# Four conv/attention layers on four images: front halves that overlap, and an attention output with pixels on the partitions

## The chip, the cores and the metric

One Trainium2 chip, one core of it. The metric is the device time of one execution of the whole program in microseconds (us), as the median of several runs. Five engines run their own instruction lists, each in the order in which it is written: TensorE (PE in the profile), VectorE (DVE), ScalarE (ACT), GpSimd (POOL) and SyncE (SP, which only issues transfers here). They meet through semaphores: an engine that waits holds up everything behind the waiting instruction in its own list.

## The reference

Four images of 128 channels x 32 x 32 pixels pass four layers one after the other; all numbers are float32.

```python
# layer 0: attention in 8x8 windows, 8 heads, then an MLP
qkv = layernorm(win) @ in_w.T + in_b
o = softmax(q k^T / sqrt(dh)) v;  win = win + o @ out_w.T + out_b
y = y + silu(layernorm(y) @ fc1_w.T + fc1_b) @ fc2_w.T + fc2_b
# layer 1: two deformable convolutions with batch norm and leaky ReLU
h = bn_lrelu(dcn(x, w_off1, b_off1, w1, b1, k=1))   # 128 -> 64 channels, 1 tap
h = bn_lrelu(dcn(h, w_off2, b_off2, w2, b2, k=3))   # 64 -> 128 channels, 9 taps
x = x + h                     # dcn samples its input at computed places, bilinearly
# layer 2: group norm, then attention over all 1024 pixels
scores = einsum('bcm,bcn->bmn', q, k) * C ** -0.5
x = x + einsum('bmn,bcn->bcm', softmax(scores), v)
# layer 3: criss-cross attention (each pixel with its row and its column)
return gamma * out + x
```

## The kernel before

Each image goes through these stages, and the names are used below:

- **front**: layer 0 and the first 1x1 convolution. PE transposes the image (`pixel_major`, L1185), DVE and ACT normalise it, PE transposes it back (`channel_major`, L1193) and makes q and k (L1216, L1217), v (L1227) and the window scores in four groups (`scores_of`, L1242). For each group DVE subtracts the row maximum (`shift_of`, L919 and L921), ACT takes the exponential (L602), PE transposes (L1254) and multiplies (L1274); MLP (L1312, L1320); the 1x1 convolution L1330 ends the front.
- **middle**: SP writes the result four times into a table in HBM (L444), POOL gathers 8 x 128 table rows (L521), DVE blends them into `h1`, SP writes `h1` into a second table, PE computes the 27 offset planes of the 9 taps (L1338, L1348, L1356), and DVE turns them into row numbers (`sampling`, L850).
- **gather run**: 8 tiles x 9 taps = 72 indirect gathers on POOL (L533) into two slots; behind them per tile DVE blends (L999, L1003, L1008), PE transposes (L1372) and, per two tiles, convolves (L1384).
- **attention** of layer 2: q, k and v (L1407, L1417); then 8 tiles of 128 query pixels, each with scores of 128 x 1024 (L1428), the negated maximum on DVE (L1050, L1052), the exponential on ACT (L713), the division by its sum on DVE (`pa` times `rden`, L1067), 8 transposes in two halves (L1450) with a copy by ACT after each half (L727), and per two tiles the product with v (L1457, 256 wide). This gives channels on the partitions; DVE adds it to the image (`x4`, L1057).
- **criss-cross** of layer 3 (L1468 to L1534), and the output.

The eight PSUM banks are split: banks 0 to 3 for the front and the middle, bank 4 (`GB`) for the convolution behind the gathers, banks 5 to 7 (`YB`) for layers 2 and 3. Each engine has a generator per image, and a string of digits in `ORDERS` says whose next step comes (`weave`). `FILLS` says how many idle matmuls (L1179, a bf16 identity of 512 columns) PE runs at each place in front of a wait; they compute nothing. The front of image b starts on PE with this wait, which puts it behind both offset computations of the image before:

```python
                else:
                    pe.wait_ge(logits, at(logits, b - 1))
                    fill(b, 0)
                pe.wait_ge(x_loaded, at(x_loaded, b))
                pixel_major(b, 0, x0)
```

POOL's list is image after image: 8 gathers of the first table, 72 of the second, and so on. The first table of an image is written when its 1x1 convolution is in SBUF and the gathers of the image before from that table have landed.

## Time and profile before

| | |
|---|---|
| device time, median of 3 runs | 810.37 us (802.52 to 814.37) |
| the profiled execution: its device time, its span | 807.9 us, 806.1 us |
| PE busy / DVE / ACT / POOL | 635.3 / 474.1 / 282.2 / 345.9 us |
| PE idle matmuls (L1179) | 401, 106.4 us |
| mean granted TensorE clock | 0.859 of 2.4 GHz |

A busy share says how long an engine had an instruction in work, not how much of it was needed. In the rows below, a start time counts from the start of the span; "x16" merges 16 instructions; what stands in brackets is the idle time just before and what ended it. A float32 matmul shows as two instructions, a transpose as one.

### The profile page before, as it was taken

The numbers are of one execution on the slowest core, as the hardware profiler recorded it, in microseconds if no ns is written. First come the engines' busy times: TensorE is split into PE (matmuls) and PEld (weight loads), VectorE is DVE, ScalarE is ACT, GpSimd is POOL, SyncE is SP. The second block draws the span as 40 slices with busy tenths as digits, with TensorE's granted clock in tenths as the row PEclk, the third lists the DMA queues.
The fourth block names the chain that finished last, engine by engine and source line by source line (L and its number), as shares of the span: only waits on it lengthen the run. The fifth ranks groups of instructions, "written<-read, shape, count | busy, mean of one in ns | idle before, by whom it ended". The sixth has DMA issues, their size and how long they took to land.

```text
span 806.1 us, 10106 instructions
## 1 busy us (share of the span) xinstructions
PE 635.3 (79%) x3963; PEld 414.6 (51%) x3963; DVE 474.1 (59%) x978; ACT 282.2 (35%) x489; POOL 345.9 (43%) x370
## 2 busy tenths in 40 slices
PE   8687345686778879889799898997969787877875
PEld 4465213554544557666455666755445454544553
DVE  5533236777555799786668689675656548322314
ACT  3232223123235344346254343552522341232240
POOL 9000116777612677770317777503077775000000
PEclk9675766599588799999799899997999999799997
DMA  4000232333323233330423333204233332000000
GB/s 131 1 1 27 72 86 79 100 97 104 118 66 91 72 100 104 99 103 23 131 63 102 98 92 98 73 1 125 59 100 101 99 100 72 27 0 1 0 1 27
DMA packets 52118, 57.30 MB, mean 71 GB/s; under 512 B 39810, under 2 KB 40680, under 8 KB 51944
## 3 DMA queue, kind: packets, MB, share of 16 engines
q0 software_dynamic: 16224, 42.13, 17.6%
q1 hardware_dynamic: 35848, 14.55, 6.3%
q8 instruction: 31, 0.51, 0.3%
q14 instruction: 15, 0.12, 0.1%
HBM read 45.96 MB, written 10.69 MB: 70 GB/s over the span
## 4 chain that ended last, share of the span: by engine, by line
PE 32%; POOL 31%; issue 14%; DVE 13%; DMA 5%; ACT 4%; SPq 1%; POOLq 0%; DVEq 0%
POOL g2t L533 29%; PE ps L1179 4%; PE ps L1384 3%; PE ps L1457 3%; POOL k L521 2%; PE ps L1428 2%; PE ps L1312 2%; PE ps L1320 2%; PE ps L1407 2%; DVE g2t L999 2%; PE ps L1242 1%; PE ps L1480 1%; ACT paT L727 1%; PE ps L1450 1%; DMA table2b<-y 1%
## 5 line engine op out<-in xcount | busy, mean ns | idle before, releaser
L533 POOL DMA_INDIRECT g2t<-table2b,idx x144 | 146.9, 1020 | 81.4 <-issue 81.4
L533 POOL DMA_INDIRECT g2t<-table2a,idx x144 | 146.8, 1019 | 80.9 <-issue 61.6
L1179 PE MATMUL ps<-identb 128*128 128x512 bf16 x401 | 106.4, 399 | 7.7 <-DMA identb<-in_identb 2.5
L999 DVE TENSOR_TENSOR g2t<-g2t,w 128x1152 f32<-128x1152 f32 x64 | 84.0, 1354 | 38.9 <-DMA g2t<-table2b,idx 23.2
L521 POOL DMA_INDIRECT k<-table,idx x32 | 31.1, 972 | 169.2 <-DMA table<-y 160.7
L1457 PE MATMUL ps<-paT,va 128*128 128x256 f32 x256 | 68.1, 426 | 7.6 <-ACT paT L727 7.6
L1179 PEld LDWEIGHTS ps<-identb 128*128 128x128 bf16 x401 | 39.5, 102 | 57.7 <-issue 17.4
L1428 PE MATMUL ps<-ka,qa 128*128 128x512 f32 x128 | 64.6, 629 | 3.4 <-ACT pa L713 2.7
L1457 PEld LDWEIGHTS ps<-paT,va 128*128 128x128 f32 x256 | 53.5, 214 | 19.5 <-ACT paT L727 11.0
L1450 PE MATMUL ps<-wt,pa 128*128 128x128 f32 x256 | 42.4, 289 | 24.9 <-ACT paT L727 23.5
L1050 DVE TENSOR_REDUCE nmx<-ps 128x1 f32<-128x1024 f32 x32 | 39.1, 1221 | 36.0 <-PE ps L1428 36.0
L713 ACT ACTIVATE pa<-ps,nmx 128x1024 f32<-128x1024 f32 x32 | 35.6, 1114 | 69.8 <-DVE nmx L1052 69.7
L1384 PE MATMUL ps<-valT,wt 128*128 128x256 f32 (+1 forms) x160 | 51.6, 470 | 2.7 <-ACT valT L684 2.7
L1450 PEld LDWEIGHTS ps<-wt,pa 128*128 128x128 f32 x256 | 30.2, 146 | 39.4 <-ACT paT L727 27.9
L727 ACT COPY paT<-ps 128x512 f32<-128x512 f32 x64 | 37.3, 583 | 37.1 <-PE ps L1450 36.9
L679 ACT COPY valT<-ps 128x512 f32<-128x512 f32 x32 | 18.6, 583 | 85.3 <-PE ps L1372 85.3
L1003 DVE TENSOR_TENSOR half<-g2t 128x1152 f32<-128x1152 f32 x32 | 43.5, 1358 | 1.1
L1384 PEld LDWEIGHTS ps<-valT,wt 128*128 128x128 f32 (+1 forms) x160 | 33.9, 229 | 16.9 <-issue 7.7
L1242 PE MATMUL ps<-k,q 64*128 64x128 f32 x256 | 35.3, 340 | 7.4 <-DVE vb L408 4.8
L1372 PE MATMUL ps<-wt,val 128*128 128x128 f32 x128 | 21.5, 293 | 22.7 <-DVE val L1008 22.7
L1242 PEld LDWEIGHTS ps<-k,q 64*128 64x128 f32 x256 | 31.9, 238 | 12.2 <-issue 8.7
L1428 PEld LDWEIGHTS ps<-ka,qa 128*128 128x128 f32 x128 | 24.0, 204 | 23.6 <-issue 19.5
(229 smaller groups left out, 1050.1 us busy)
## 6 DMA issues: line engine op xcount, KB each, us to landing
table<-y SPq DMA_DIRECT2D x16, 256.0 KB, 3.7
g2t<-table2a,idx POOLq DMA_INDIRECT x144
g2t<-table2b,idx POOLq DMA_INDIRECT x144
x<-in_x SPq DMA_DIRECT2D x4, 512.0 KB, 3.5
table2a<-y SPq DMA_DIRECT2D x8, 256.0 KB, 3.7
table2b<-y SPq DMA_DIRECT2D x8, 256.0 KB, 3.7
out<-yo SPq DMA_DIRECT2D x4, 512.0 KB, 3.6
wt<-in_weights SPq DMA_DIRECT2D x1, 1218.5 KB, 6.2
```

Source lines behind the costliest of these rows:

```text
L521: g.indirect_dma_start(out=g1t[:, t, :], out_offset=None, in_=table1, in_offset=bass.IndirectOffsetOnAxis(ap=idx1[:, t, :], axis=0)).then_inc(
L533: g.indirect_dma_start(out=g2t[:, t % SLOTS, tap, :], out_offset=None, in_=table2[b % 2], in_offset=bass.IndirectOffsetOnAxis(ap=idx2[:, b ...
L727: sc.copy(paT[:, (m // 2) % 2, 4 * hf:4 * hf + 4, o:o + P], ps[:, YB + 2, :].rearrange("p (t k) -> p t k", k=P)).then_inc(a_pT_sb, 1)
L999: last = v.tensor_tensor(gv[:, part, :], gv[:, part, :], wv[:, part, :].to_broadcast([P, 2 * TAPS, CH]), ALU.mult)
L1003: v.tensor_tensor(half[:, :, :], g2t[:, s, :, 0:2 * CH], g2t[:, s, :, 2 * CH:], ALU.add).then_inc(slot_free, 1)
L1050: v.tensor_reduce(nmx[:, s:s + 1], banks(YB, 2), AX_X, ALU.max).then_inc(dve_own, 1)
L1179: mm(ps[:, bank, :].rearrange("p (n k) -> p n k", k=P), identb[:, :], identb[:, :].unsqueeze(1).to_broadcast([P, BANK // P, P]), start=Tru ...
L1242: last = mm(ps[:, jj, P * w:P * (w + 1)], q2[r, GW * g + w, :, :].rearrange("p e s -> p (e s)"), k2[r, GW * g + w, :, :].rearrange("p e s ...
L1384: last = mm(ps[:, GB, 0:2 * P], wcol("conv2", k * C, (k + 1) * C)[0:r, :], valT[0:r, k, :], start=(k == 0), stop=(k == TPAIRS - 1))
L1428: last = mm(ps[:, YB + hf, :], qa[:, P * m:P * (m + 1)], ka[:, half_of(hf)], start=True, stop=True)
L1450: last = tr(ps[:, YB + 2, P * t:P * (t + 1)], pa[:, m % 2, px], ident)
L1457: last = mm(ps[:, YB + 2, 0:2 * P], va[:, t, :], paT[:, q % 2, t, :], start=(t == 0), stop=(t == TILES - 1))
```

## The change

Five things change together.

1. The front of image b waits only for `x2` of the image before (the end of its MLP), no longer for its offsets. To make that possible its normalisation, q, k, v and scores stay in banks 0 and 1, the middle moves into banks 2 and 3, and `g1t` gets memory of its own instead of that of `k2`. From the transposed probabilities on (`probs_T`), the front still waits for the offsets of the image before.
2. For the first image the window scores alternate between banks 0, 1 and 5, 6, and the transposes between banks 2 and 7; for the last image the scores of layer 2 alternate between banks 5, 6 and 0, 1, and its transposes between 7 and 2.
3. The copies of k (two per half) go from DVE to ACT. One of two block copies in layer 3 goes from DVE to ACT.
4. In layer 2 the probabilities are no longer divided by their sum. The product is made per tile of 128 pixels with the transposed probabilities as the stationary operand and v moving (128 wide), so that pixels lie on the partitions; ACT divides the 128 x 128 result (`sc.mul` into `oq`), and PE transposes two tiles back for `x4`. The factor C ** -0.5 is folded into q, and the maximum is written negated, which drops L1052.
5. `ORDERS` and `FILLS` are new: 358 idle matmuls for 401. POOL's string is the same.

```diff
                 else:
-                    pe.wait_ge(logits, at(logits, b - 1))
+                    pe.wait_ge(x2_ready, at(x2_ready, b - 1))
                     fill(b, 0)
...
                 def probs_T(g, jj):
-                    if g or jj:
+                    if b and g + jj == 0:
+                        pe.wait_ge(logits, at(logits, b - 1))
...
-                    for e in range(2):
-                        last = v.tensor_scalar(k2[:, 8 * hf:8 * hf + 8, e, :],
+                    for e in range(2):
+                        last = sc.activation(k2[:, 8 * hf:8 * hf + 8, e, :],
+                                             ps[:, qk_bank(b, hf) + 1, :].rearrange("p (w s) -> p w s", s=S), ACT.Identity,
+                                             bias=(BK0, BK1)[e], scale=hb[:, e:e + 1])
...
-                    v.tensor_scalar(nmx[:, s:s + 1], nmx[:, s:s + 1], -C ** -0.5, None, ALU.mult).then_inc(a_max, 1)
...
-                    v.tensor_scalar(pa[:, s, :], pa[:, s, :], rden[:, s:s + 1], None, ALU.mult).then_inc(a_probs, 1)
...
+                    act.wait_ge(a_rden, at(a_rden, b, m + 1))
+                    act.wait_ge(a_o, at(a_o, b, m + 1))
+                    sc.mul(oq[:, m % 2, :], ao_at(b, m), rden[:, m % 2:m % 2 + 1]).then_inc(a_on, 1)
...
-                            last = mm(ps[:, YB + 2, 0:2 * P], va[:, t, :], paT[:, q % 2, t, :],
-                                      start=(t == 0), stop=(t == TILES - 1))
...
+                def a_out(m):
+                    pe.wait_ge(a_pT_sb, at(a_pT_sb, b, 2 * m + 2))
+                    if b == last_b and m:
+                        pe.wait_ge(a_on, at(a_on, b, m))
+                    for t in range(TILES):
+                        last = mm(ao_at(b, m), paT[:, m % 2, t, :], va[:, t, :], start=(t == 0), stop=(t == TILES - 1))
+                    last.then_inc(a_o, 1)
...
+                    a_probs_T(m, 0)
+                    yield
+                    a_probs_T(m, 1)
+                    yield
+                    if b == last_b and m and m % 2 == 0:
+                        a_out_T(m // 2 - 1)
+                        yield
+                    if b == last_b and m + 2 < TILES:
+                        a_scores_of(m + 2)
+                        yield
+                    a_out(m)
+                    yield
```

Three places of PE's list show how the new strings move the work. **First place, behind the 1x1 convolution of the first image.** Before, the middle of that image comes first and the second image's front (its transposes L1185 and L1193) after it:

```order
L1330 MATMUL ps<-conv_s,x 128x67 x8
L1338 MATMUL ps<-wt,y 64x128 x8
L1179 MATMUL ps<-identb 128x512 x3
L1348 MATMUL ps<-hrow,w_off 96x512
L1350 MATMUL ps<-hrow,w_off 96x512
L1348 MATMUL ps<-hrow,w_off 96x512
L1350 MATMUL ps<-hrow,w_off 96x512
L1356 MATMUL ps<-stack,shifted_off 128x27 x8
L1185 MATMUL ps<-wt,x 128x128 x8
L1193 MATMUL ps<-wt,xt 128x128 x4
```

In the changed kernel (its line numbers are its own: L1237 and L1246 are the transposes, L1273 and L1279 q and k, L1231 idle matmuls, L1293 v, L1412 to L1432 the middle):

```order
L1402 MATMUL ps<-conv_s,x 128x67 x4
L1237 MATMUL ps<-wt,x 128x128 x8
L1246 MATMUL ps<-wt,xt 128x128 x8
L1273 MATMUL ps<-xn,in_wg 128x512
L1279 MATMUL ps<-xn,in_wg 128x512
L1273 MATMUL ps<-xn,in_wg 128x512
L1279 MATMUL ps<-xn,in_wg 128x512
L1231 MATMUL ps<-identb 128x512 x24
L1412 MATMUL ps<-wt,y 64x128 x8
L1293 MATMUL ps<-in_wg,xn 128x128 x8
```

The second image's transposes, q and k now stand ahead of the first image's middle.

**Second place, around the 1x1 convolution of the third image**, which ends its front. Before, it stands behind most of the first image's criss-cross (L1490 to L1518) and behind the last tile of the second image's gather run (L1372, L1384):

```order
L1490 MATMUL ps<-ka,qa 32x32 x32
L1500 MATMUL ps<-ka,qa 32x32 x32
L1504 MATMUL ps<-hmask,identb 128x256
L1179 MATMUL ps<-identb 128x512 x5
L1372 MATMUL ps<-wt,val 128x128 x4
L1193 MATMUL ps<-wt,xt 128x128 x4
L1312 MATMUL ps<-xn,fc_g 128x512 x4
L1510 MATMUL ps<-lw,swb 128x256
L1320 MATMUL ps<-q,wt 128x512 x4
L1384 MATMUL ps<-valT,wt 128x256 x5
L1518 MATMUL ps<-wt,pa 128x128 x4
L1330 MATMUL ps<-conv_s,x 128x67 x8
```

In the changed kernel (L1448 is the transpose of a gathered tile, L1541 and L1551 the attention product and its transpose, L1402 the 1x1 convolution, L1588 the start of the criss-cross, L1237 the fourth image's front):

```order
L1541 MATMUL ps<-va,paT 128x128 x8
L1448 MATMUL ps<-wt,val 128x128 x4
L1551 MATMUL ps<-wt,oq 128x128 x2
L1231 MATMUL ps<-identb 128x512 x3
L1402 MATMUL ps<-conv_s,x 128x67 x4
L1231 MATMUL ps<-identb 128x512 x6
L1402 MATMUL ps<-conv_s,x 128x67 x4
L1588 MATMUL ps<-x,wqk 48x512 x2
L1601 MATMUL ps<-wt,x 128x128 x4
L1448 MATMUL ps<-wt,val 128x128 x4
L1237 MATMUL ps<-wt,x 128x128 x8
```

The 1x1 convolution now stands behind the seventh gathered tile and ahead of the eighth (the second L1448) and of the whole criss-cross.

**Third place, two tiles of the last image's attention.** Before:

```order
L1428 MATMUL ps<-ka,qa 128x512 x2
L1179 MATMUL ps<-identb 128x512 x11
L1450 MATMUL ps<-wt,pa 128x128 x8
L1428 MATMUL ps<-ka,qa 128x512 x2
L1450 MATMUL ps<-wt,pa 128x128 x8
L1457 MATMUL ps<-paT,va 128x256 x8
```

In the changed kernel (L1515 scores, L1533 transposes, L1541 the product, L1551 the transpose back):

```order
L1515 MATMUL ps<-ka,qa 128x512 x2
L1541 MATMUL ps<-va,paT 128x128 x8
L1533 MATMUL ps<-wt,pa 128x128 x8
L1551 MATMUL ps<-wt,oq 128x128 x2
L1515 MATMUL ps<-ka,qa 128x512 x2
L1541 MATMUL ps<-va,paT 128x128 x8
```

There the scores of the tile after next stand between the transposes of a tile and its product, and no idle matmuls are left. For the other images the scores of the next tile still stand first in each tile.

## Rows read from the trace of the kernel before

**Rows 1.** The page, chain of work that ended last, by engine
```profile
PE 32%; POOL 31%; issue 14%; DVE 13%; DMA 5%; ACT 4%; SPq 1%; POOLq 0%; DVEq 0%
```

**Rows 2.** Timeline of POOL (start us, us, what): first and last gathers
```profile
95.67 1.02 POOL L521 DMA_INDIRECT k<-table,idx  x1 [73.75 <-DMA table<-y]
124.87 0.94 POOL L533 DMA_INDIRECT g2t<-table2a,idx  x1 [19.28 <-DVE idx L850]
237.59 1.15 POOL L521 DMA_INDIRECT k<-table,idx  x1 [19.83 <-DMA table<-y]
266.29 0.94 POOL L533 DMA_INDIRECT g2t<-table2b,idx  x1 [18.65 <-issue]
391.89 0.94 POOL L521 DMA_INDIRECT k<-table,idx  x1 [29.91 <-DMA table<-y]
420.07 0.94 POOL L533 DMA_INDIRECT g2t<-table2a,idx  x1 [18.35 <-issue]
583.73 0.94 POOL L533 DMA_INDIRECT g2t<-table2b,idx  x1 [19.48 <-issue]
677.29 0.94 POOL L533 DMA_INDIRECT g2t<-table2b,idx  x1 [0.30 <-issue]
```

**Rows 3.** Busy time by stretch: us; PE, PEld, DVE, ACT, POOL; clock, DMA
```profile
266.00:385.00 119.00, 104.77 (x806) 73.89 (x805) 95.81 (x180) 55.78 (x96) 74.06 (x72) 0.95 0.28 85
420.00:547.00 127.00, 116.18 (x861) 81.59 (x859) 97.43 (x182) 55.33 (x95) 75.54 (x72) 0.94 0.25 75
707.00:778.00 71.00, 55.35 (x227) 32.88 (x226) 20.02 (x36) 19.66 (x35) 0.00 (x0) 0.95 0.00 0
```

**Rows 4.** The same stretches, idle matmuls (L1179) alone: PE, PEld, clock, DMA
```profile
266.00:385.00 119.00, 7.86 (x28) 2.73 (x28) 0.95 0.28 85
420.00:547.00 127.00, 15.63 (x64) 6.10 (x64) 0.94 0.25 75
```

**Rows 5.** Timeline of PE in the third image's front, single steps
```profile
280.68 1.88 PE L1428 MATMUL ps<-ka,qa 128*128 128x512 f32 x4
282.62 1.02 PE L1216 MATMUL ps<-xn,in_wg 128*128 128x512 f32 x2
291.29 1.68 PE L1242 MATMUL ps<-k,q 64*128 64x128 f32 x16 [1.37 <-DVE vb L408]
304.01 0.66 PE L1254 MATMUL ps<-wt,probs 128*128 128x128 f32 x4
366.36 1.95 PE L1480 MATMUL ps<-wt,pa 128*128 128x128 f32 x16
379.64 2.52 PE L1384 MATMUL ps<-valT,wt 128*128 128x256 f32 x10
382.75 1.90 PE L1330 MATMUL ps<-conv_s,x 128*128 128x67 f32 x16
```

**Rows 6.** Timelines of ACT, DVE and PE in the first image's front
```profile
18.76 2.76 ACT L588 ACTIVATE q<-ps,fold,vec 128x512 f32<-128x512 f32 x4
22.47 2.96 DVE L905 TENSOR_SCALAR k<-ps,hb,fold 128x512 f32<-128x512 f32 x4 [0.19 <-DVE rowf L827]
32.65 3.09 PE L1242 MATMUL ps<-k,q 64*128 64x128 f32 x16 [2.58 <-DVE probs L921]
35.67 2.32 PE L1179 MATMUL ps<-identb 128*128 128x512 bf16 x5
```

**Rows 7.** Timelines of PE and ACT in the last image's attention
```profile
707.28 1.96 PE L1428 MATMUL ps<-ka,qa 128*128 128x512 f32 x4
726.63 3.72 PE L1457 MATMUL ps<-paT,va 128*128 128x256 f32 x16 [0.68 <-ACT paT L727]
722.65 1.11 ACT L713 ACTIVATE pa<-ps,nmx 128x1024 f32<-128x1024 f32 x1 [2.58 <-DVE nmx L1052]
```

**Rows 8.** Chain of waits in order of time: the last product of that attention
```profile
773.28 3.73 PE ps L1457 x16
```

**Rows 9.** All gathers of one table: ns least, median, most; first, last start
```profile
L533 POOL DMA_INDIRECT g2t<-table2a,idx x144: 940/946/2012, 124.9 to 516.3; - x144
```

More of the change, by code:

```diff
@@ L278, in quarter @@
             return slice(q * 2 * P, (q + 1) * 2 * P)
-        BQE, BQO, BK0, BK1, BV, BOUT, BF0, BF1, S2, T2, GBV, RV2, BKW = (fold[:, n:n + 1] for n in range(13))
+        BQE, BQO, BK0, BK1, BV, BOUT, BF0, BF1, S2, T2, GBV, RV2, BKW, BQA = (fold[:, n:n + 1] for n in range(14))
         ident = wcol("ident")
@@ L756, in batch @@
                 act.wait_ge(c_pT, at(c_pT, b))
-                for n in range(2):
+                for n in range(3):
                     last = sc.copy(bd[W * n:W * (n + 1), :, W * n:W * (n + 1)],
@@ L1129, in batch @@
                 dve.wait_ge(c_pT, at(c_pT, b))
-                for n in range(2, 4):
+                for n in range(3, 4):
                     last = v.tensor_copy(bd[W * n:W * (n + 1), :, W * n:W * (n + 1)],
@@ L1236, in scores_of @@
                         pe.wait_ge(v_sb_dve, at(v_sb_dve, b))
-                    else:
+                    elif b == first and g >= 2:
+                        pe.wait_ge(shifted, at(shifted, b, g - 1))
+                    elif b != first:
                         pe.wait_ge(shifted, at(shifted, b, g))
@@ new lines, in a_out, with a_out_T @@
+                def a_out(m):
+                    pe.wait_ge(a_pT_sb, at(a_pT_sb, b, 2 * m + 2))
+                    if b == last_b and m:
+                        pe.wait_ge(a_on, at(a_on, b, m))
+                    for t in range(TILES):
+                        last = mm(ao_at(b, m), paT[:, m % 2, t, :], va[:, t, :], start=(t == 0), stop=(t == TILES - 1))
+                    last.then_inc(a_o, 1)
+                def a_out_T(q):
+                    if b == last_b and q:
+                        pe.wait_ge(x4_ready, at(x4_ready, b, q))
+                    elif b != last_b:
+                        pe.wait_ge(a_exp, at(a_exp, b, min(2 * q + 3, TILES)))
+                    pe.wait_ge(a_on, at(a_on, b, 2 * q + 2))
+                    for i in range(2):
+                        last = tr(aoT_at(b)[:, P * i:P * (i + 1)], oq[:, i, :], ident)
+                    last.then_inc(a_oT, 1)
@@ L1453, in batch @@
-                    if m % 2:
-                        q = m // 2
-                        pe.wait_ge(a_pT_sb, at(a_pT_sb, b, 2 * m + 2))
-                        for t in range(TILES):
-                            last = mm(ps[:, YB + 2, 0:2 * P], va[:, t, :], paT[:, q % 2, t, :],
-                                      start=(t == 0), stop=(t == TILES - 1))
-                        last.then_inc(a_o, 1)
-                        yield
+                    a_probs_T(m, 0)
+                    yield
```

303 lines of the change are left out of this document (192 added, 111 removed).

## The prediction

> **What bounds the kernel now.** I read first the chain of waits, to see who sets the end: PE and POOL hold about a third of the span each and the gathers alone nearly all of POOL's part [rows 1]. So the next view was POOL's timeline, as a clock for the whole program: where does the gather run of each image begin and end, and what does POOL wait for in between? The runs begin at 124.9, 266.3, 420.1 and 583.7 us [rows 2], 141.4, 153.8 and 163.6 apart. A run ends where the idle time in front of the next table's first gather begins: 237.59 - 19.83 = 217.8 and 391.89 - 29.91 = 362.0; the third run's last gather starts at 516.3 [rows 9] and the fourth's at 677.29 [rows 2], and each lasts 0.95. The runs are thus 92.9, 95.7, 97.2 and 94.5 long. From the first gather of a first table to the first of the run behind it the middle takes 29.2, 28.7 and 28.2 [rows 2]. If POOL never waited for a front, a period would be about 95 + 29 = 124. It waits 20 us, 30 us and, from 517.2 to some 29 us before the fourth run, 37 us for the next image's front, and the whole question is how much of that goes.
>
> What holds the front? The busy times by stretch say it: from the start of the second run to the end of the third image's front (266 to 385) PE is busy 104.8 of 119 us, in the same stretch one image later 116.2 of 127, with the clock at 0.95 and 0.94 [rows 3]; DVE, the next, has 80% and 77%. Of PE's busy time 7.9 and 15.6 us are idle matmuls [rows 4]. So in these stretches PE does 96.9 and 100.6 us of its own work and spends 22 and 26 in waits and idle matmuls. Here PE's list is the bound, in its fixed order. The last image's attention (707 to 778) is another case: PE has work for 55 of 71 us [rows 3], and waits in a chain.
>
> All sums go against the profiled execution: span 806.1 and 807.9 with what lies around it, 2.5 below the median of the runs shown.
>
> **The change part by part.**
>
> First image's front. Its k goes to ACT behind q: q takes 2.76 for four pieces there, so k adds 2.8, but it no longer queues on DVE until 22.47 for 2.96 [rows 6]; net between -1 and +2. The second group of scores waited 2.58 for the subtraction in front of it, and five idle matmuls of 2.32 stood behind it [rows 6]; it now has banks of its own, and one idle matmul is left: -4.5. The second half of each transpose no longer waits for the copy of the first: up to 0.7 each (a piece of 512 columns on ACT [rows 6]), four times. I take -7 (bounds -2 and -9), and +1 for the second image's steps that are now queued in this image's middle. First run: 124.9 - 6 = **119**.
>
> Middle. It keeps its operations; new are the steps of the next image's front between them on DVE, ACT and PE (first place of the order). DVE has two score groups' subtractions there, for one of which PE waited 2.58 [rows 6], and the normalisation of layer 2, put at 1. Below nothing, since DVE mostly waits there for gathers and PE; above the whole 6. I take 1.5: 30.5 us from the first table's gather to the run.
>
> First period. The second image's front begins earlier by about a middle, 35 us from a 1x1 convolution to its run [rows 2, 5]; behind the start of the run only its transposes, products and MLP remain, while PE has no layer 2 yet. So POOL sets it: run 94 + 0.3 + 30.5 = **125** (141.4 before).
>
> Second period. Here PE sets it. Out of the stretch from 266 to 385 go: the early front (16 transposes at 0.66 for four, q and k 4 x 1.02, v 1.95, two groups of scores at 1.68: 12), the criss-cross of the first image (its v twice 1.95, its q and k 2 x 1.02, the small energies and the swap put at 2: 8) and the last convolution pair (2.52 with its transposes: 3.5). Into it come three of four q and k products of layer 2 (3.1), v (1.95), two score tiles (2 x 1.88), a transpose half (0.66) and the transposes back (16 in quarters of 0.66: 1.3): 11 [rows 5]. Own work: 96.9 - 23.5 + 11 = 84.5. On top stand 58 idle matmuls of the new string in this stretch, about 0.25 each [rows 4], 14.5, and waits that they don't cover. Bounds: 97 (idle matmuls partly outside waits) and 107 (22 as now). I take 101. From the end of the 1x1 convolution, 382.75 + 1.90 [rows 5], to the first gather at 391.89 [rows 2] are 7.2 us. Period: 101 + 7.2 + 30.5 = **139** (153.8).
>
> Third period, the same way: 100.6 own, out 8.6 of the early front (its scores stay), 5 of the criss-cross and 3.5 of the convolution, in 12; own 95.5, which is high since the row durations overlap a little; 51 idle matmuls are 12.7. I take 106 (bounds 99 and 118): **144** (163.6). Fourth run at 119 + 125 + 139 + 144 = 527.
>
> Pixel-major output and the last image. Dropping the division by DVE and the factor takes nothing off PE. Elsewhere attention is hidden behind the run, so only the last image's counts. There two products lie 15.5 us apart, (773.28 - 726.63) / 3 [rows 7, 8], 7.8 per tile. In the new list a tile is scores 1.96, two transpose halves 2 x 0.66, product 1.95, half a pair of transposes back 0.33: 5.5, with the overlap of the rows 4.8 [rows 5, 7]. ACT has an exponential of 1.11, two copies and the new scaling, whose cost no row shows: above 0.7, the price of a 512-wide operation [rows 6], below a quarter of it; I take 0.3, since it has a quarter of the columns; with copies at 0.7 at most ACT stays under 3 per tile and is covered by the scores that now stand ahead of the product (third place). Without that cover each tile pays the exponential, 1.1. I take 5.3 per tile: -20 (bounds -24 and 0). Against it, the third image's last products and two additions now stand ahead of the last group norm on PE and DVE: +3 (0 to 8). Separate banks in the last criss-cross: -1.5. The last run ends at 678.2, 127.9 before the end; now 109.4.
>
> Twice as many stationary loads belong to the product, 512 for 256. The row of the same form, 16 pieces of 128 columns with a new stationary each, takes 1.95 [rows 5], against 3.72 for 16 of 256 [rows 7]: two narrow ones cost 3.9 for 3.72, so the loads are hidden, and the sum gets nothing. The Trainium skill, "TensorE: Matmul & The Clock Gate", section "LDWEIGHTS (loading the stationary operand)", gives a load its columns over 1.2 in ns, 107 for 128; as an estimate by that page, 256 loads more would be 27 us if none hid behind a matmul, and the time 760; the two rows leave that no chance of its own.
>
> Sum: 527 + 94.5 (run) + 109.4 = 731 span, + 1.8 = **733**.
>
> **The rivals.**
>
> POOL sets all periods: PE, with the early front and the criss-cross moved into the middles, keeps pace with the gathers. For it: the order puts the third image's 1x1 convolution ahead of the last gathered tile. Against: PE's own 84.5 and 95.5 leave under 11 us and nothing for waits. Periods 125, 127, 127: 119 + 379 + 94.5 + 109.4 = 702, time 704.
>
> The mixing eats it: three images share PE's list, and a step that waits for ACT or DVE holds the two others. For it: 14 us of PE's waits in the stretch now. Periods two and three stay at 153.8 and 163.6: 119 + 125 + 317.4 + 203.9 = 765, time 767.
>
> The overlap does nothing: the second wait, in front of the transposed probabilities, holds the front where it was, and only the last attention gains: about 790. Against: that wait falls at the start of a run, when 95 us of run are left.
>
> Slower, by one mechanism: gathers grow longer where DVE is busier beside them, on POOL, which then bounds every period. The least gather is 0.940, the median 0.946, the longest 2.01 [rows 9]. If all were as long as the longest, 288 would cost 288 x 1.07 = 307 us more and the time would be 1040; it decides from 77 / 288 = 0.27 us per gather. Against: the third run, the longest, is only 2.7 above the fourth. This is a rule of the Trainium skill, "SBUF — State Buffer", section "Who interferes with whom": a VectorE operation in some modes, or with two SBUF inputs, and a GpSimd one exclude each other for a whole instruction; the median beside a DVE that is busy 80% speaks against its mattering here.
>
> **How the numbers follow.** Chances: forecast, 714 to 754, 0.50; POOL alone, 692 to 714, 0.22; the mixing, 754 to 792, 0.20; no overlap, 0.05, of which 0.04 within 2%; longer gathers 0.03. Two per cent, 794 to 826, is about what a measurement of this kernel tells from no change. Faster 0.93, same 0.04, slower 0.03. The likeliest case is 733. The range 695 to 778 takes in the POOL case and most of the mixing, and leaves out 0.03 below and 0.14 above.
>
> **What would show it.** In POOL's timeline: first run at 119 (right if 115 to 122), the second 125 behind it with its first table's gather directly behind the run; the third and fourth 139 and 144 behind theirs, with POOL idle some 12 to 18 us for the table; gathers with a median of 0.95. Between the third run's start and the 1x1 convolution PE over 85% busy. Last products 5 to 6 us apart, and 110 us from the last gather to the end. It is wrong if the middles grow beyond 35, if the last product comes every 7 us or more, or if POOL never waits.

## The result, and the profile after

| | before | after |
|---|---|---|
| device time, median | 806.4 us (802.3 to 814.4, 4 runs) | 737.7 us (736.2 to 744.1, 4 runs) |
| ratio, 95% interval | | 0.919 (0.911 to 0.928) |
| span of the profiled execution | 806.1 us | 735.2 us |

The changed kernel is 8.1% faster; 733 was forecast, and 737.7 measured. POOL's timeline after (start, length, what; in brackets the idle time before and what ended it), the same gathers as [rows 2]; L562 is a gather of a first table, L574 of a second:

```profile
88.16 1.02 POOL L562 DMA_INDIRECT g1t<-table,idx  x1 [66.14 <-DMA table<-y]
116.37 0.94 POOL L574 DMA_INDIRECT g2t<-table2a,idx  x1 [18.35 <-DVE idx L905]
212.76 0.95 POOL L562 DMA_INDIRECT g1t<-table,idx  x1 [0.30 <-issue]
242.73 0.94 POOL L574 DMA_INDIRECT g2t<-table2b,idx  x1 [19.82 <-issue]
353.66 0.94 POOL L562 DMA_INDIRECT g1t<-table,idx  x1 [18.26 <-DMA table<-y]
386.20 0.94 POOL L574 DMA_INDIRECT g2t<-table2a,idx  x1 [21.79 <-issue]
502.51 0.95 POOL L562 DMA_INDIRECT g1t<-table,idx  x1 [21.66 <-DMA table<-y]
531.91 0.94 POOL L574 DMA_INDIRECT g2t<-table2b,idx  x1 [19.64 <-issue]
624.95 0.94 POOL L574 DMA_INDIRECT g2t<-table2b,idx  x1 [0.30 <-issue]
```

The four runs begin at 116.4, 242.7, 386.2 and 531.9. Against before:

| stage | before | forecast | after | change |
|---|---|---|---|---|
| start of the first run | 124.9 | 119 | 116.4 | -8.5 |
| period 1 | 141.4 | 125 | 126.4 | -15.0 |
| period 2 | 153.8 | 139 | 143.5 | -10.3 |
| period 3 | 163.6 | 144 | 145.7 | -17.9 |
| fourth run and end | 222.4 | 203.9 | 203.3 | -19.1 |

The changes add up to -70.8, but for rounding the 70.9 between the two spans. POOL waits 0.3, 18.3 and 21.7 us for the first tables, 20, 30 and 37 before.

Busy time by stretch (us; PE, PEld, DVE, ACT and POOL busy with instruction counts; granted clock, DMA) from a run's start to the end of the next front, as [rows 3]:

```profile
243.00:343.00 100.00, 90.14 (x655) 62.98 (x655) 69.85 (x110) 44.67 (x83) 70.78 (x72) 0.98 0.35 101
386.00:490.00 104.00, 97.41 (x686) 66.06 (x686) 74.39 (x116) 49.41 (x88) 73.02 (x72) 0.98 0.31 92
```

The idle matmuls (L1231) alone in the same stretches, as [rows 4]:

```profile
243.00:343.00 100.00, 12.73 (x51) 5.07 (x52) 0.98 0.35 101
386.00:490.00 104.00, 12.50 (x51) 4.83 (x51) 0.98 0.31 92
```

PE's own work is 90.1 - 12.7 = 77.4 and 97.4 - 12.5 = 84.9 us. PE still looks like the bound; experiments 5 and 6 speak against it. DVE's timeline at the end of the first of these stretches shows what else may hold the front: the third image's MLP ends with L1010 (two halves), queued behind the blend of the second image's last gathered tile (L1048 to L1057), and that blend waits 3.02 us for the last gathers:

```profile
337.14 2.63 DVE L1048 TENSOR_TENSOR g2t<-g2t,w 128x1152 f32<-128x1152 f32 x2 [3.02 <-DMA g2t<-table2b,idx]
339.81 1.36 DVE L1052 TENSOR_TENSOR half<-g2t 128x1152 f32<-128x1152 f32 x1
341.20 0.76 DVE L1057 TENSOR_TENSOR val<-half 128x576 f32<-128x576 f32 x1
341.87 1.40 DVE L1010 SCALAR_TENSOR_TENSOR x<-ps,vec,x 128x512 f32<-128x512 f32 x2
```

The last image, PE's timeline: group norm (L1470), first scores (L1515), two of eight products (L1541), the last product and one of the closing matmuls:

```profile
655.02 0.38 PE L1470 MATMUL ps<-gn,wt 128*128 128x1 f32 x2 [0.78 <-DVE yo L1196]
665.46 3.60 PE L1515 MATMUL ps<-ka,qa 128*128 128x512 f32 x8
672.61 1.95 PE L1541 MATMUL ps<-va,paT 128*128 128x128 f32 x16
676.99 1.95 PE L1541 MATMUL ps<-va,paT 128*128 128x128 f32 x16
702.14 2.05 PE L1541 MATMUL ps<-va,paT 128*128 128x128 f32 x16 [0.73 <-ACT paT L774]
724.76 3.75 PE L1652 MATMUL ps<-bd,va 128*128 128x128 f32 x16 [1.89 <-ACT bd L812]
```

A tile takes (702.14 - 672.61) / 7 = 4.2 us, 7.8 before [rows 7, 8]. But the norm comes 29.1 us behind the end of the last gather (625.89); before, its matmul at 695.48 came 17.3 behind. Both are taken up below.

### The profile page after: what moved, and what is told of

Its sections match the earlier page's. It is cut to its first block and busy times, and to the rows that moved or that the text cites. A ratio compares the mean times of both kernels' runs of the same rounds, so it can differ in the third digit from the quotient of the medians.

```text
span 735.2 us, 10652 instructions
## 1 busy us (share of the span) xinstructions
PE 603.6 (82%) x4208; PEld 409.6 (56%) x4208; DVE 430.0 (58%) x895; ACT 305.3 (42%) x541; POOL 343.4 (47%) x370
## 5 line engine op out<-in xcount | busy, mean ns | idle before, releaser
L574 POOL DMA_INDIRECT g2t<-table2a,idx x144 | 146.9, 1020 | 83.9 <-issue 64.4
L574 POOL DMA_INDIRECT g2t<-table2b,idx x144 | 143.4, 996 | 82.7 <-issue 82.7
L1048 DVE TENSOR_TENSOR g2t<-g2t,w 128x1152 f32<-128x1152 f32 x64 | 84.0, 1353 | 30.1 <-DMA g2t<-table2a,idx 14.8
L1231 PE MATMUL ps<-identb 128*128 128x512 bf16 x358 | 94.2, 402 | 4.2 <-DMA identb<-in_identb 2.7
L562 POOL DMA_INDIRECT g1t<-table,idx x32 | 32.0, 999 | 114.9 <-DMA table<-y 106.1
L1541 PE MATMUL ps<-va,paT 128*128 128x128 f32 x512 | 68.7, 290 | 10.2 <-ACT paT L774 10.2
L1541 PEld LDWEIGHTS ps<-va,paT 128*128 128x128 f32 x512 | 63.9, 201 | 18.1 <-ACT paT L774 14.4
L1515 PE MATMUL ps<-ka,qa 128*128 128x512 f32 x128 | 64.1, 627 | 3.4 <-ACT pa L763 3.0
L1231 PEld LDWEIGHTS ps<-identb 128*128 128x128 bf16 x358 | 36.2, 104 | 48.8 <-issue 14.1
L1533 PE MATMUL ps<-wt,pa 128*128 128x128 f32 x256 | 39.0, 280 | 11.7 <-ACT paT L774 9.8
L1460 PE MATMUL ps<-valT,wt 128*128 128x256 f32 (+1 forms) x160 | 45.2, 424 | 4.1 <-ACT valT L732 4.1
L1533 PEld LDWEIGHTS ps<-wt,pa 128*128 128x128 f32 x256 | 30.0, 142 | 26.3 <-ACT paT L774 12.8
L1052 DVE TENSOR_TENSOR half<-g2t 128x1152 f32<-128x1152 f32 x32 | 43.5, 1358 | 1.1
L774 ACT COPY paT<-ps 128x512 f32<-128x512 f32 x64 | 36.6, 585 | 17.3 <-PE ps L1533 17.1
L1448 PE MATMUL ps<-wt,val 128*128 128x128 f32 x128 | 22.9, 308 | 22.8 <-DVE val L1057 22.7
L782 ACT ACTIVATE oq<-ps,rden 128x128 f32<-128x128 f32 x32 | 11.8, 367 | 68.0 <-PE ps L1541 68.0
L1460 PEld LDWEIGHTS ps<-valT,wt 128*128 128x128 f32 (+1 forms) x160 | 30.3, 205 | 16.4 <-ACT valT L732 7.1
L1515 PEld LDWEIGHTS ps<-ka,qa 128*128 128x128 f32 x128 | 23.4, 203 | 23.0 <-issue 18.7
L1448 PEld LDWEIGHTS ps<-wt,val 128*128 128x128 f32 x128 | 16.9, 158 | 28.9 <-issue 14.7
```

What stands on the lines that cost most here:

```text
L562: g.indirect_dma_start(out=g1t[:, t, :], out_offset=None, in_=table1, in_offset=bass.IndirectOffsetOnAxis(ap=idx1[:, t, :], axis=0)).then_inc(
L574: g.indirect_dma_start(out=g2t[:, t % SLOTS, tap, :], out_offset=None, in_=table2[b % 2], in_offset=bass.IndirectOffsetOnAxis(ap=idx2[:, b ...
L774: sc.copy(paT[:, m % 2, 4 * hf:4 * hf + 4, :], ps[:, apT_bank(b, hf), :].rearrange("p (t k) -> p t k", k=P)).then_inc(a_pT_sb, 1)
L1048: last = v.tensor_tensor(gv[:, part, :], gv[:, part, :], wv[:, part, :].to_broadcast([P, 2 * TAPS, CH]), ALU.mult)
L1052: v.tensor_tensor(half[:, :, :], g2t[:, s, :, 0:2 * CH], g2t[:, s, :, 2 * CH:], ALU.add).then_inc(slot_free, 1)
L1231: mm(ps[:, bank, :].rearrange("p (n k) -> p n k", k=P), identb[:, :], identb[:, :].unsqueeze(1).to_broadcast([P, BANK // P, P]), start=Tru ...
```

## The experiments

Every time is the median of a kernel's runs; stages are read from its profiled execution.

**1. The early front put back, as one block** behind the offsets of the image before. PE's list, first image's middle:

```diff
-L1237 MATMUL ps<-wt,x 128x128 x8
-L1246 MATMUL ps<-wt,xt 128x128 x8
...
 L1412 MATMUL ps<-wt,y 64x128 x8
...
 L1432 MATMUL ps<-stack,shifted_off 128x27 x8
+L1237 MATMUL ps<-wt,x 128x128 x8
+L1246 MATMUL ps<-wt,xt 128x128 x8
```

> The changed kernel, but the second, third and fourth image's early front (its transposes, normalisation, q, k, v and the first two groups of scores with their subtractions) stands again behind the offsets of the image before on PE, ACT and DVE, and waits for them; all else stays. Theory (the overlap takes work out of the stretch behind the start of a run, where PE sets the end of the next front): the first run starts at 116 as now or 1 earlier; the periods grow from 126.4, 143.5 and 145.7 to about 137, 155 and 155, and POOL's waits for the table grow by the same; the end from the last gather stays at 110; time about 768. Rival (the early start is worth nothing, since the front is held in front of its transposed probabilities anyway; the gain is the new mixing and the attention): periods unchanged within 3, time under 745.

Measured: 810.6 us (808.7 to 814.0), ratio to the kernel before 1.010 (1.006 to 1.014). Periods 145.0, 177.4 and 163.8: more than either theory said, since the runs themselves grew from 93 to 96 us to 115.8, 125.2 and 110.1. POOL's timeline, inside two of these runs:

```profile
162.95 1.34 POOL L574 DMA_INDIRECT g2t<-table2a,idx  x1 [18.85 <-DVE half L1052]
317.98 1.34 POOL L574 DMA_INDIRECT g2t<-table2b,idx  x1 [28.82 <-DVE half L1052]
```

The third tile's gathers wait for the first slot, which is free when DVE has blended the first tile, and DVE's list has the block ahead of that blend. The rival falls. But POOL's waits for the tables, 0.3, 19.5 and 24.0, are hardly longer than in the changed kernel (0.3, 18.3, 21.7), where the theory had them grow as the periods do, and the first run starts at 121.9 for 116.4, behind a middle of 33.7. So what this kernel pays for is the place of the block, more than its lateness.

**2. The old order for the new operations.**

```diff
-                    pe.wait_ge(x2_ready, at(x2_ready, b - 1))
+                    pe.wait_ge(logits, at(logits, b - 1))
```

with `ORDERS` and `FILLS` of the kernel before (in the last image's attention and behind it the new ones).

> The changed kernel with the order of the work and the idle matmuls of the kernel before (steps matched by name, the new steps beside those they belong to) and the wait on the offsets in front of the front; banks, k on ACT, pixel-major output and the last image's attention stay new. It is the late front with a mixing that was made for it. Theory (the overlap shortens the periods, the rest the ends): periods of about 142, 153 and 163 as before, first run at 117 to 120, from the last gather to the end 98 to 112; time 765 to 785. Rival (the new banks and operations shorten the periods by themselves): periods under 130, 146 and 150, time under 750.

Measured: 805.9 us (801.4 to 811.1), ratio 1.002 (0.998 to 1.006). First run at 117.1, end 97.5 behind the last gather, but periods 141.1, 173.3 and 183.4: two are 20 us longer than in the kernel before. Period one is that of the kernel before in all its parts: a run of 92.9, a wait for the table of 19.5 and a middle of 28.7, for 92.9, 19.8 and 28.7; in the changed kernel they are 96.1, 0.3 and 30.0. So the 15 us of period one come from the overlap and its order, not from the new operations. With the old order these gain their share at both ends and lose it between. Groups of PE by line (busy, mean ns, idle before and its releasers), first of this kernel:

```profile
L1515 PE MATMUL ps<-ka,qa 128*128 128x512 f32 x128 | 69.5, 672 | 25.6 <-DVE x L1105 25.1 <-ACT va L756 0.5
```

and of the changed kernel:

```profile
L1515 PE MATMUL ps<-ka,qa 128*128 128x512 f32 x128 | 64.1, 627 | 3.4 <-ACT pa L763 3.0 <-DVE x L1105 0.4
```

Scores wait 25 us for `x4`, 10 of them in each of the two long periods: the transposes back use the scores' bank, a wait that the old form didn't have there. In the same periods the runs take 107.3 and 107.2, 12 and 10 more than in the kernel before, as gathers wait for slots; how the two share the 20 us is not shown. In the new order 3.0 us of the wait for `x4` are left.

**3. The last image in the others' form.**

```diff
-        first, last_b = 0, B - 1
+        first, last_b = 0, B
```

> The changed kernel, but the last image's layers 2 and 3 use the banks and the order of the other images: no second pair of banks for the scores, one bank for both transpose halves, the product's transposes behind every second tile. The pixel-major product stays. Theory (the scores that stand ahead of the product, with banks of their own, cover the exponential and the copies): the four runs start as now within 1; from the last gather to the end 110 grows by 15 to 20; time about 755. Rival (the pixel-major output alone gives the gain of the last attention): grows by under 5, time under 743.

Measured: 788.6 us (783.5 to 789.2). The end grew from 109.3 to 155.3, by 46, and is 27 longer than in the kernel before: both theories were far too low. The rest lies in the periods, 4.7 us in period one alone, whose middle took 34.7 for 30.0. PE's timeline, one tile:

```profile
683.16 1.88 PE L1515 MATMUL ps<-ka,qa 128*128 128x512 f32 x4
684.88 0.60 PE L1533 MATMUL ps<-wt,pa 128*128 128x128 f32 x4
688.08 0.66 PE L1533 MATMUL ps<-wt,pa 128*128 128x128 f32 x4 [2.60 <-ACT paT L774]
689.41 3.57 PE L1541 MATMUL ps<-va,paT 128*128 128x128 f32 x16 [0.68 <-ACT paT L774]
```

ACT's list has the next tile's exponential ahead of the first copy, so PE waits 2.6 us for that copy in seven of eight tiles; its granted clock is 0.80 over this attention (1.00 in the changed kernel), and the product takes 3.57 for 1.95. A tile costs (753.16 - 679.86) / 7 = 10.5 us. From the first scores to the end of the last product it is 86.2 us, for 38.7 in the changed kernel and 69.7 in the kernel before. So the second banks and the order make the gain. That the product by pixels costs time by itself is not shown: of the 16.5 us more than before, about 12 lie in seven products that took 3.4 to 3.8 us for 1.95, and this attention has no idle matmuls, where the kernel before has 62, at a clock of 0.95 [rows 3].

**4. The first image's banks undone.**

```diff
-            return YB if b == first and g % 2 else 0
+            return 0
-            return YB + 2 if b == first and jj else 2
+            return 2
```

> The changed kernel, but the first image's window scores use one pair of banks and its transposed probabilities one bank, with the waits that the other images have. Theory (4.5 us for the scores' wait and up to 0.7 for each of four transposes): the first run starts 4 to 7 later than at 116.4, the periods stay within 1, time about 743. Rival (the first front's gain is the k copies on ACT and the order): the first run within 1 of 116.4, time 737.

Measured: 738.8 us (737.5 to 741.1), first run at 119.9 for 116.4, periods within 0.3. PE's waits in this front have the one of [rows 6] again (in all, times, longest):

```profile
PE ps L1308 <- DVE probs L970: 2.6, 1, 2.6
```

So the banks are worth about 3.5 us at first sight, just below the theory's 4 to 7. But kernels with the same front and the new banks began their first run at 114.3 to 118.4, and the start goes with the granted clock of the first 85 us: 0.90 for 114.3 (experiment 5), 0.88 for 116.4 (the changed kernel), 0.86 for 117.0 (experiment 6), 0.82 for 118.4 (experiment 12), and with one more DVE instruction ahead 0.80 for 119.9 (experiment 7). Here it was 0.84, where an estimate between the first four gives 117.7. That leaves some 2 us for the banks.

**5. No idle matmuls in the two stretches.** In `FILLS` 109 of 358 are set to 0, for example, for the fourth image:

```diff
-    "00410000e20010000000000d0b2011i00000000000000",
+    "00000000000000000000000d0b2011i00000000000000",
```

> The changed kernel without the 109 idle matmuls that stand between the third image's first transposed probabilities and its 1x1 convolution, and between the same places of the fourth image (some 51 in each stretch from the start of a run to the end of the next front's list). Theory (PE's list is the bound there, and the idle matmuls stand partly outside waits): periods two and three shrink by 3 to 8 each, POOL's waits of 18.3 and 21.7 with them; time 725 to 732. First rival (they lie wholly in waits, which are set by ACT and DVE): periods unchanged within 1, time 737. Second rival (they hold the clock): the granted clock of the stretches falls from 0.98 to under 0.9, the float32 matmuls there get longer, and the periods grow by 5 or more; time over 747.

Measured: 739.4 us (732.4 to 745.4); periods two and three 144.8 and 145.6 for 143.5 and 145.7. Busy time by stretch:

```profile
243.00:343.00 100.00, 83.50 (x587) 60.28 (x585) 68.13 (x102) 42.68 (x81) 70.85 (x71) 0.91 0.33 100
386.00:490.00 104.00, 89.56 (x637) 64.03 (x636) 74.72 (x115) 49.39 (x88) 69.88 (x72) 0.95 0.30 92
```

PE is busy 6.6 and 7.9 us less. That is little more than half of the idle matmuls' 12.7 and 12.5, since the rest of its work took longer, at a clock of 0.91 and 0.95 for 0.98. The periods move by 1.3 and -0.1: the first rival, with a part of the second.

**6. Half the product for two images.**

```diff
-                    for t in range(TILES):
+                    n_t = TILES // 2 if b < 2 else TILES
+                    for t in range(n_t):
```

> The changed kernel with the attention product of the first two images summed over 4 of 8 pixel tiles: 64 stationary loads and matmul pairs less per image, at 1.95 us for 8 pairs 7.8 us of PE per image, in the stretches of periods two and three; ACT and DVE do what they did. Theory (PE's own list sets these periods): each 5 to 8 shorter, time 721 to 728. Rival (the waits on ACT and DVE set them, and PE would only wait longer): both within 2, time 734 to 738.

Per image 32 of 64 products, 64 of 128 instructions, go. Measured: 739.7 us (738.3 and 741.0); periods two and three 146.8 and 142.8, together 0.4 more than in the changed kernel. Period three is 2.9 shorter and period two 3.3 longer, so neither holds as it stands: the theory had 5 to 8 less in each, the rival a change of at most 2. What PE was spared shows in period three alone, and the sum doesn't gain. In period two DVE's blend of the last tile waited still longer for the gathers than in the changed kernel:

```profile
340.00 2.63 DVE L1048 TENSOR_TENSOR g2t<-g2t,w 128x1152 f32<-128x1152 f32 x2 [4.28 <-DMA g2t<-table2b,idx]
```

**7. Eight taps gathered.**

```diff
-                    for tap in range(TAPS):
+                    for tap in range(TAPS - 1):
...
+                v.memset(g2t[:, :, TAPS - 1, :], 0.0)
```

> The changed kernel with 8 of the 9 taps gathered (the ninth is a slot of zeros): 64 gathers per run for 72, so each run is 10 us shorter; PE, DVE and ACT do what they did. Theory (POOL sets period one, PE's list periods two and three): period one 126 to 116, periods two and three shorter by under 3, with POOL's waits longer by 8 to 10 (27 and 31); the last run 10 shorter, of which the end keeps what the third image's attention and criss-cross, that lie behind it on PE, leave; time 715 to 728. Rival (POOL sets all periods, its waits for the table being a shadow of its own late gathers): all four runs and periods 10 shorter, time 697.

Measured: 732.8 us (734.2 and 731.4). Runs of 87.7, 90.4, 86.5 and 86.3; periods 124.8, 146.7 and 143.6; POOL's waits 23.8 and 27.8, longer by 5.5 and 6.2. POOL doesn't set periods two and three alone; the rival falls. But period one shrank by 1.6 and not by 10: its run was 8 shorter and its middle 36.8 us for 30.0. Busy time in the offset products, this kernel:

```profile
224.00:242.00 18.00, 17.04 (x51) 9.89 (x52) 8.05 (x16) 6.76 (x12) 0.00 (x0) 0.56 0.23 58
```

and the changed one:

```profile
229.00:240.00 11.00, 9.63 (x51) 5.71 (x50) 7.32 (x15) 6.54 (x12) 0.00 (x0) 1.00 0.38 95
```

The same number of matmuls, 51, took 17.0 us at a granted clock of 0.56 and 9.6 at 1.00. Period two grew by 3.2, though its run was 2.3 shorter. Its last blend no longer waits for gathers, and what waits is the MLP's end behind it (L1011 here), for PE's product:

```profile
345.27 0.75 DVE L1011 SCALAR_TENSOR_TENSOR x<-ps,vec,x 128x512 f32<-128x512 f32 x1 [0.52 <-PE ps L1393]
```

**8. The division back on DVE.**

```diff
+                    v.tensor_scalar(pa[:, s, :], pa[:, s, :], rden[:, s:s + 1], None, ALU.mult).then_inc(a_probs, 1)
...
-                    sc.mul(oq[:, m % 2, :], ao_at(b, m), rden[:, m % 2:m % 2 + 1]).then_inc(a_on, 1)
+                    sc.copy(oq[:, m % 2, :], ao_at(b, m)).then_inc(a_on, 1)
```

> The changed kernel with the division by the sum back on DVE (probabilities times 1 / sum ahead of the transposes) and a plain copy in place of ACT's scaled one. Theory (in the runs this is hidden behind the gathers and PE's list; in the last image it stands in the chain from exponential to transposes): periods within 2 of 126.4, 143.5, 145.7; the last attention up to 1 per tile longer; time 738 to 747. Rival (taking the division off DVE is what let PE's mixed list run without waits): periods two and three 5 or more longer each; time over 752.

Measured: 738.4 us (737.6 to 740.8), periods 126.5, 148.0 and 145.2. DVE has 454.5 us of work for 430.0, and it costs nothing that the time shows; in the last image a division is 0.75 us and lies beside the product of the tile before. But period two is 4.5 longer, where the theory had 2 at most: its run took 97.3 for 92.7, and POOL's wait behind it stayed as it was:

```profile
357.85 0.95 POOL L562 DMA_INDIRECT g1t<-table,idx  x1 [17.88 <-DMA table<-y]
```

The last gather ends at 631.3 for 625.9, and the last group norm comes at 655.03 for 655.02, since it waits for the third image's output in both. So the delay is not seen in the time.

**9. Each middle ahead of other images' steps.** DVE's list, second image's middle:

```diff
-L968 TENSOR_REDUCE mx<-ps 128x16
-L970 TENSOR_TENSOR probs<-ps,mx 128x1024
...
 L890 TENSOR_TENSOR logit<-ps,row 128x72
...
 L923 TENSOR_TENSOR w<-wrow,frac 128x72 x4
+L968 TENSOR_REDUCE mx<-ps 128x16
+L970 TENSOR_TENSOR probs<-ps,mx 128x1024
```

> The changed kernel with each middle's last steps (offset products, their sampling, the exponential) ahead of the steps of other images that stood between them on PE, ACT and DVE (scores and subtractions of the next front, group norm and output of the image before). Theory (those steps lengthen the middles, first table's gather to run, from about 28.2 to 30.0, 32.5 and 29.4): middles 28 to 29 each, and since the front behind is not held by PE's work, most of it is kept: time 731 to 735. Rival (the steps that now stand behind the start of the run come late there and lengthen POOL's wait by as much): time 737 to 739.

Measured: 769.8 us (765.2 to 772.3), both wrong by 30 us. Periods 122.2, 157.1 and 158.7. The middles did shrink, to 28.2, 31.4 and 28.4, but three runs grew to 107.4, 106.4 and 102.9, and POOL's timeline shows the slot again:

```profile
271.70 1.34 POOL L574 DMA_INDIRECT g2t<-table2b,idx  x1 [11.32 <-DVE half L1052]
428.88 1.34 POOL L574 DMA_INDIRECT g2t<-table2a,idx  x1 [11.18 <-DVE half L1052]
```

The steps that were moved now stand, with all that waits for them, between the end of the middle, which starts the run, and the first blend in DVE's list.

**10. The MLP's end ahead of the last blend**, for the third and fourth image. DVE's list:

```diff
+L1010 SCALAR_TENSOR_TENSOR x<-ps,vec,x 128x512 x2
 L1048 TENSOR_TENSOR g2t<-g2t,w 128x1152 x2
 L1052 TENSOR_TENSOR half<-g2t 128x1152
 L1057 TENSOR_TENSOR val<-half 128x576
-L1010 SCALAR_TENSOR_TENSOR x<-ps,vec,x 128x512 x2
```

> The changed kernel with the end of the third and fourth image's MLP (two additions on DVE, the 1x1 convolution on PE, its copy on ACT) ahead of the blend of the eighth gathered tile of the image before (and of a few steps of the image two before). Theory (in period two DVE waits 3.0 us for the last gathers with that addition queued behind, so the gathers' own end sets the next table; in period three the blend, 4.7 us, stands ahead of it): POOL's waits for the table fall from 18.3 and 21.7 by 2 to 3 each; time 731 to 734. Rival (PE's products end so late that the addition gains nothing): waits within 1, time 737.

Measured: 732.1 us (729.0 to 740.0), ratio to before 0.910 (0.905 to 0.915): its interval overlaps that of the changed kernel, so a gain is not shown. In the profiled execution, its longest, POOL's waits are 20.3 and 19.0 for 18.3 and 21.7: the theory in period three, not in period two, where the products of the MLP were now late and L1010 waited for them, twice like this:

```profile
342.69 0.75 DVE L1010 SCALAR_TENSOR_TENSOR x<-ps,vec,x 128x512 f32<-128x512 f32 x1 [2.58 <-PE ps L1392]
```

**11. The third image in the last image's form.**

```diff
-        first, last_b = 0, B - 1
+        first, last_b = 0, B - 2
-            return 0 if b == last_b and m % 2 else YB
+            return 0 if b >= last_b and m % 2 else YB
```

> The changed kernel with the last image's form of layers 2 and 3 (scores in two pairs of banks, transposes in two banks, scores ahead of the product) for the third image too, whose attention runs beside the fourth image's gathers when the banks of the front are free; its steps are put among the gathered tiles by estimated times. Theory (the third image's attention, some 10.5 us per tile in its old form, ends its criss-cross 12 us later behind the last gather than before, and the fourth image's group norm waits for it): runs start as now, group norm at 638 to 644 for 655, from the last gather to the end 94 to 99 for 109; time 721 to 728. Rival (the end hangs on the last gathered tile, its convolution and the norm, not on the third image): end 107 or more, time 735 to 739.

Measured: 734.7 us (725.6 to 740.5), too wide a spread to show a gain in time. Group norm 21.6 us behind the last gather for 29.1, end 101.7 for 109.3: half of the theory's gain. DVE blended the last two tiles, at 632.4 and 637.1, behind the third image's output (631.2), and the norm now waited for them.

**12. Experiments 10 and 11 with better places,** and idle matmuls in the waits of the end (`FILLS`, fourth image):

```diff
-    "00410000e20010000000000d0b2011i00000000000000",
+    "00410000e20010000000000000000ii66000000000986",
```

> The changed kernel with the third image's attention in the last image's form (as in the run on that alone, its 21 idle matmuls in that attention taken out and its steps placed 2 us later behind the gathered tiles), with the MLP's end ahead of the last blend, without the 8 idle matmuls around the third image's 1x1 convolution, and with 35 idle matmuls in waits of the end that hold no other work. Theory (the third image's criss-cross ends ahead of the last gathered tile, and the end runs at the higher clock): runs start as in the changed kernel or up to 4 us earlier; group norm of the last image 13 to 17 us behind the last gather for 29.1; last product to end of span 28 for 31; time 708 to 722. Rival (the last gathered tile's own chain of blend, transposes, convolution and norm takes what the criss-cross took): group norm 20 or more behind the last gather, time 726 to 735.

Measured: 729.2 us (721.7 to 732.8, 6 runs), ratio to before 0.907 (0.902 to 0.912) beside 0.919 (0.911 to 0.928): the lowest median of all, 8.5 us below that of the changed kernel and 2.9 below that of experiment 10. Its interval and the changed kernel's overlap by 0.001, so that this gain is not quite shown. The profiled execution is its shortest, span 719.9. Of PE's timeline:

```profile
643.89 0.38 PE L1470 MATMUL ps<-gn,wt 128*128 128x1 f32 x2 [0.93 <-DVE gn L1076]
712.17 2.05 PE L1654 MATMUL ps<-bd,va 128*128 128x128 f32 x16 [0.55 <-ACT bd L812]
```

and of POOL's:

```profile
351.86 0.94 POOL L562 DMA_INDIRECT g1t<-table,idx  x1 [13.28 <-DMA table<-y]
386.56 0.94 POOL L574 DMA_INDIRECT g2t<-table2a,idx  x1 [25.01 <-issue]
498.73 0.95 POOL L562 DMA_INDIRECT g1t<-table,idx  x1 [18.99 <-DMA table<-y]
```

The norm now comes 15.4 us behind the last gather (628.51), as the theory said. POOL's waits for the tables fell by 5.0 and 2.7; of the first, 2.2 went back into a middle of 34.7, and the fourth run is 100.1 long, 6 more, with waits for slots again. The end from the last product takes 28.5 for 31.0.

## Why the prediction was right, and where it was not

**The time was right, by the mechanism it named for period one and by one that the runs don't bear out for periods two and three.** The overlap and its order make most of the gain: without them (experiments 1 and 2) the time is that of the kernel before. In period one that is shown part by part (experiment 2). Behind it both experiments also pay waits for slots that neither kernel has, and neither parts the overlap from the order that goes with it.

**First run**, -6 forecast, -8.5 found. The one wait of 2.6 that the banks remove was read rightly; the idle matmuls and transposes behind it were summed as if all lay on the path. What the sum left out is the clock: over the first 85 us it was 0.74 in the kernel before and 0.88 in the changed one. Carried on from the four kernels under experiment 4 (4.1 us for 0.08), an estimate, that would be 7 of the 8.5 us, so the agreement here is in good part luck. Whether the change raises that clock or the two executions happened to differ is not shown.

**Period one**, 125 for 126.4: the gather of the next first table stands directly behind the run (0.30 idle), and with the late front of experiment 2 the wait of 19.5 is back. That POOL sets it is only half supported by experiment 7, where 8 us of run were lost again in a slow middle.

**Periods two and three**, 139 and 144 for 143.5 and 145.7. The step "Here PE sets it" is wrong for period two, and at most a part of the truth for period three. Its terms were off too: own work 84.5 and 95.5 against 77.4 and 84.9. Without the idle matmuls the two periods together are 1.2 longer, without half the product 0.4 (experiments 5 and 6). That 139 and 144 came near is luck. In period two the end of the front is tied, by its place in DVE's list, to the last gather: blend, MLP end, 1x1 convolution, table. So the run itself sets the period, with a tail of 18.3 us: in experiments 8 and 9 this run was 4.6 and 14.7 longer, and the wait behind it 17.9 and 18.2 all the same. That is nearer to the rival in which POOL sets all periods, which had no such tail. Close behind comes the chain of the MLP's products; that fits experiments 6, 7 and 10, each of which takes one away and meets the other. In period three the blend no longer waits for gathers (there is no such wait ahead of its last blend), but still stands ahead of the MLP's end. PE has a part there, since half the product less took 2.9 us off this period; what sets it is open. Only in experiment 12, which changes order, idle matmuls and the third image's form together, do both waits shrink clearly in one trace. In period two a busy share of 90% in the engine was not the bound; what stood ahead of the one instruction that mattered was.

**"Elsewhere attention is hidden behind the run"** holds for the new order alone. In the others' form a tile costs 10.5 us where nothing else fills PE (experiment 3), and in the old order its waits have a part in the 20 us by which two periods grow (experiment 2). "Dropping the division by DVE and the factor takes nothing off PE" held for the time: with the division back it is the same, though period two is 4.5 longer (experiment 8).

**The end**, 109.4 forecast, 109.3 found, is luck, three errors that cancel. From the first scores to the end of the last product it fell from 69.7 to 38.7, by 31 where -20 was said (5.3 per tile for 4.2: PE works almost without a gap, and the rows overlap more than was taken off). "The third image's last products ... +3 (0 to 8)" was +12: the sum counted the instructions moved and not the chain in which they wait, the third image's whole criss-cross. The criss-cross banks, -1.5, were swamped: from the last product to the end it is 31.0 for 29.1, at a granted clock of 0.77 for 0.85. Experiments 11 and 12 confirm the second point, by taking 7.5 and 13.7 us back, and so does experiment 8, where the norm stayed in its place while the last gather came 5.4 later.

**The cover** by scores ahead of the product was named, but "without that cover each tile pays the exponential, 1.1" was far too low: the tile grows by 6.3 (experiment 3), the copies' wait and the lower clock included.

**What was excluded.** The product's 256 more loads cost nothing that PE's rows show, the kernel before's and the changed kernel's:

```profile
L1457 PE MATMUL ps<-paT,va 128*128 128x256 f32 x256 | 68.1, 426 | 7.6 <-ACT paT L727 7.6
L1541 PE MATMUL ps<-va,paT 128*128 128x128 f32 x512 | 68.7, 290 | 10.2 <-ACT paT L774 10.2
```

Experiment 6, which takes 128 of these 512 away, gains nothing either. The Trainium skill, "TensorE: Matmul & The Clock Gate", section "LDWEIGHTS (loading the stationary operand)", gives a load of 128 columns 107 ns, an estimate of 27 us for 256 if none were hidden. The trace's loads of L1541 take 201 ns in the mean, so unhidden they would be 51 us; the two rows differ by 0.6.

**What was not quite excluded.** Longer gathers: the median is 0.946 us as before [rows 9], the longest 2.12. But with the division back on DVE the 288 gathers of the second tables were busy 298.2 us, for 290.3 in the changed kernel and 293.7 in the kernel before, and its second run took 4.6 more (experiment 8). So the rival's mechanism may be at work in a small size, a few us over four runs. The rule of the Trainium skill, "SBUF — State Buffer", section "Who interferes with whom", by which a VectorE operation can lock GpSimd out of the ports that they share, would fit; no run here tells it from another cause.

## What to carry to other kernels

Before an engine with 90% busy time is called the bound, look for the one instruction that starts the next stage and read what stands ahead of it in its own engine's list: here a blend that waited for the very transfers whose successor it released. A moved step takes its whole chain of waits with it, so price what comes to stand behind it, above all whatever frees a buffer; two slots of gathers turned a step moved by a few places into 30 us. And a form that gains nothing in the old order (the product by pixels) can be right together with the banks and the order that fill its gaps.

## What was unexpected of the hardware

The granted clock differs between stretches and executions by enough to hide a change of a few us: 51 matmuls around the offset products took 17.0 us at 0.56 and 9.6 at 1.00, and the same front ended 4 us apart at 0.90 and 0.82. Without idle matmuls in two busy stretches the clock was 0.91 and 0.95 for 0.98, and PE's other work took back 6.1 and 4.7 us of the 12.7 and 12.5 that were saved; in experiments 3, 4, 6 and 8, with these idle matmuls in place, it was 0.95 to 1.00. In the end of the last image 23 idle matmuls put into waits went with a clock of 0.94 for 0.77, shown in these two rows, the changed kernel's and that of experiment 12:

```profile
704.00:735.00 31.00, 17.05 (x207) 13.66 (x205) 9.43 (x23) 9.27 (x13) 0.00 (x0) 0.77 0.04 17
```
```profile
691.00:720.00 29.00, 20.09 (x232) 13.10 (x230) 9.35 (x23) 9.27 (x13) 0.00 (x0) 0.94 0.05 19
```

The same closing matmuls took 2.05 us there (L1654) for 3.75 (L1652).
